# Rebuilding the expert stage of a one-core layer: bias by a matmul, a high slot per expert, low parts on VectorE

## What was changed

The experts are taken in the order 3, 4, 5, 6, 7, 0, 1, 2, which is that of their loads, and all loops over them are written out. Each has a slot of its own for the high part of its weights, in buffers that the Mamba block has done with. The bias enters PSUM by one more matmul for each expert: its moving operand holds the high parts of the 8 biases in rows 0 to 7 and the low parts in rows 32 to 39, its stationary operand selects the expert's row of both; these are made early in the attention stage. The bias load that broadcast 2 MB is gone, as are the bias additions on VectorE; ScalarE reads PSUM. Seven PSUM banks serve the experts. All low parts of the expert weights are taken by VectorE. Group 7 is written out: in it ScalarE makes the high part of the first expert between two Silus, and VectorE its low part ahead of the products with the decays. VectorE takes all four low parts of the last output projection's weights, two of which were GpSimd's, and the sum of squares over the partitions is taken behind the last output projection.

```diff
@@ tiles and slots
+        be_raw = sb("be_raw", [P, DM])
+        be_hl = sb("be_hl", [P, DM], F32R)
+        sel = sb("sel", [P, NE, P], F32R)
...
-        we_h = sb("we_high", [P, 2, KC, DM], F32R)
+        weg_h = sb("we_high_g", [P, 2, KC, DM], F32R)
+        wex_h = sb("we_high_x", [P, 2, KC, DM], F32R)
...
+        weo_h = wo_h[:, :, :].rearrange("p (s k) n -> p s k n", s=2)
+        wel_h = wo_l[:, :, :].rearrange("p (s k) n -> p s k n", s=2)
+        e_high = [(wex_h, weg_h, weo_h, wel_h)[p // 2][:, p % 2] for p in range(NE)]
@@ GpSimd
-            for q in range(2):
-                weights_low(NG - 1, q)
             group_rstd(NG - 1)
             rstd_of(2)
-            def expert_low(e, s):
-                pool.wait_ge(weh_ready, e * 2 + 1)
-                pool.tensor_tensor(we_l[:, bass.ds(e, 1), 0:2].rearrange("p o k n -> p (o k) n"),
-                                   we[:, bass.ds(e, 1), 0:2].rearrange("p o k n -> p (o k) n"),
-                                   we_h[:, s, 0:2], ALU.subtract).then_inc(wel_pool, 1)
...
@@ ScalarE
+            act.wait_ge(ld_be, 32)
+            act.activation(be_hl[0:BROWS, :], be_raw[0:BROWS, :], ACT.Copy).then_inc(be_high, 1)
...
                 for h in range(2):
                     silu(g + 2, h, xs)
+                    if last and h == 0:
+                        act.wait_ge(ld_we, 16 * (NE - SLOTS))
+                        act.wait_ge(proj_psum, NG * 2 + 4)
+                        expert_high(0)
...
+            expert_high(1)
             act.wait_ge(gate_psum, 2 * NG)
+            for p in (2, 3):
+                expert_high(p)
+            act.wait_ge(ld_we0, 16)
             act.wait_ge(o_psum, NG)
+            for p in (4, 5):
+                expert_high(p)
             act.wait_ge(xt_psum, 3)
             act.activation(x_h, ps[:, 6, :].rearrange("p (k n) -> p k n", k=KC), ACT.Copy).then_inc(x_parts, 1)
+            act.wait_ge(ld_we12, 32)
+            for p in (6, 7):
+                expert_high(p)
+            def relu(p, cols=slice(0, DM), h=0):
+                act.wait_ge(e_psum, p + h + 1)
+                if p >= 4:
+                    act.wait_ge(e_added, p - 3)
+                e = ORDER[p]
+                act.activation(re_[:, p % 4, cols], ps[:, E_BANK[p] + h, cols], ACT.Relu,
+                               scale=wsel[:, e:e + 1]).then_inc(r_ready, 1)
@@ VectorE
+            dve.tensor_copy(sel[0:BROWS], cst[0:BROWS, C_SEL:C_SEL + NE].unsqueeze(2).to_broadcast([BROWS, NE, P])
+                            ).then_inc(be_ready, 1)
+            dve.wait_ge(be_high, 1)
+            dve.tensor_tensor(be_hl[BLO:BROWS, :], be_raw[BLO:BROWS, :], be_hl[BLO:BROWS, :],
+                              ALU.subtract).then_inc(be_ready, 1)
...
+            def expert_low(p, hs=(0, 1)):
+                e = ORDER[p]
+                for h in hs:
+                    dve.wait_ge(weh_ready, p * 2 + h + 1)
+                    dve.tensor_tensor(we_l[:, e, 2 * h:2 * h + 2], we[:, e, 2 * h:2 * h + 2],
+                                      e_high[p][:, 2 * h:2 * h + 2], ALU.subtract).then_inc(wel_ready, 1)
...
+                if last:
+                    expert_low(0)
...
+            weights_low(NG - 1, 0, wol_last, 0)
             gated(NG - 1)
-            weights_low(NG - 1, 3)
+            weights_low(NG - 1, 1, wol_last, 1)
             operand_low(NG - 1)
+            for q in (2, 3):
+                weights_low(NG - 1, q, wol_last, q)
             sum_squares(NG - 1)
-            weights_low(NG - 1, 2)
             group_variance(NG - 1)
-            expert_low(0, 0)
             add_group(NG - 1)
             dve.wait_ge(o_added, NG)
             layer_norm(2)
-            expert_low(1, 1)
+            expert_low(1)
             dve.wait_ge(x_parts, 1)
+            dve.tensor_tensor(x_l, ps[:, 6, :].rearrange("p (k n) -> p k n", k=KC), x_h,
+                              ALU.subtract).then_inc(x_parts, 1)
             take_transposed(2, 6)
-            dve.wait_ge(xt_copied, 3)
-            dve.tensor_tensor(x_l, xT[:], x_h, ALU.subtract).then_inc(x_parts, 1)
+            expert_low(2)
...                                  # the gate's choice, unchanged
+            expert_low(3)
+            for p in range(4, NE):
+                expert_low(p)
+                add_expert(p - 4)
+            for p in range(4, NE - 1):
+                add_expert(p)
@@ TensorE
+            def expert(p, bank, cols=slice(0, DM), h=0):
+                e = ORDER[p]
+                if p >= 6:
+                    pe.wait_ge(r_ready, p - 5 + h)
+                pe.matmul(ps[:, bank, cols], sel[0:BROWS, e], be_hl[0:BROWS, cols], start=True, stop=False)
                 for n in range(3):
                     for k in range(KC):
                         if n == 0 and k % 2 == 0:
-                            pe.wait_ge(weh_ready, e * 2 + (k // 2 + 1))
+                            pe.wait_ge(weh_ready, p * 2 + k // 2 + 1)
                         if n == 2 and k % 2 == 0:
-                            pe.wait_ge((wel_pool, wel_dve)[k // 2], e + 1)
+                            pe.wait_ge(wel_ready, p * 2 + k // 2 + 1)
...
+            for p in range(1, NE - 1):
+                expert(p, E_BANK[p])
             for h in range(2):
-                expert(NE - 1, 1 + h, 1, cols=halves[h])
+                expert(NE - 1, E_BANK[NE - 1] + h, cols=halves[h], h=h)
```

More of the change, by code:

```diff
@@ L69 @@
 EPS = 1e-5
-C_ID, C_TRI, C_A, C_COMB, C_LT, C_END = 0, 128, 256, 384, 416, 480
+C_ID, C_TRI, C_A, C_COMB, C_LT, C_SEL, C_END = 0, 128, 256, 384, 416, 480, 488
+ORDER = (3, 4, 5, 6, 7, 0, 1, 2)
+BLO = 32
+BROWS = BLO + NE
+E_BANK = (0, 1, 2, 3, 4, 5, 0, 1)
 def build(nc, d):
@@ L139, in build @@
             wg = early.enter_context(nc.sbuf_tensor("wg", [P, GB, KC, P], F32))
+            wx = early.enter_context(nc.sbuf_tensor("wx", [P, GB, KC, P], F32))
             A = early.enter_context(nc.sbuf_tensor("arena_a", [P, 20480], F32))
@@ L213, in build @@
         ld_ctx = [sem(f"ld_ctx{t}") for t in range(4)]
-        ld_par, ld_wdt, ld_wx, ld_wg, ld_wo, ld_we, ld_be = map(
-            sem, ["ld_par", "ld_wdt", "ld_wx", "ld_wg", "ld_wo", "ld_we", "ld_be"])
+        ld_par, ld_wdt, ld_wx, ld_wg, ld_wo, ld_be = map(
+            sem, ["ld_par", "ld_wdt", "ld_wx", "ld_wg", "ld_wo", "ld_be"])
+        ld_we, ld_we0, ld_we12 = sem("ld_we"), sem("ld_we0"), sem("ld_we12")
+        be_high, be_ready, wol_last = sem("be_high"), sem("be_ready"), sem("wol_last")
         cs_stored, ld_cs, ld_csconst = sem("cs_stored"), sem("ld_cs"), sem("ld_csconst")
@@ L240, in build @@
         wol3_ready = sem("wol3_ready")
-        weh_ready, wel_pool, wel_dve, x_parts = map(sem, ["weh_ready", "wel_pool", "wel_dve", "x_parts"])
-        lg_psum, gate_step, e_psum, t_ready, r_ready, e_added = map(
-            sem, ["lg_psum", "gate_step", "e_psum", "t_ready", "r_ready", "e_added"])
+        weh_ready, wel_ready, x_parts = map(sem, ["weh_ready", "wel_ready", "x_parts"])
+        lg_psum, gate_step, e_psum, r_ready, e_added = map(
+            sem, ["lg_psum", "gate_step", "e_psum", "r_ready", "e_added"])
         halves = (slice(0, DM // 2), slice(DM // 2, DM))
@@ L265, in _ @@
             sp.dma_start(wv, d["wv"]).then_inc(ld_wv, 16)
+            sp.wait_ge(const_set, 1)
+            for at in (0, BLO):
+                sp.dma_start(be_raw[at:at + NE, :], d["be"]).then_inc(ld_be, 16)
             def stack(i, cols, n, first, count, same, done):
@@ L310, in _, with load_expert @@
             sp.dma_start(wg[:], d["wbc"][0]).then_inc(ld_wg, 16)
-            def load_expert(e):
-                sp.dma_start(we[:, e], d["we"][e]).then_inc(ld_we, 16)
+            def load_expert(e, done):
+                sp.dma_start(we[:, e], d["we"][e]).then_inc(done, 16)
             sp.wait_ge(v_psum, 4)
@@ L322, in _ @@
                     sp.dma_start(wx[:], d["wx"][0]).then_inc(ld_wx, 16)
-                load_expert(i)
+                load_expert(i, ld_we)
             sp.wait_ge(proj_psum, 2)
@@ L357, in reload @@
                                  ).then_inc(ld_wg, 16)
-            load_expert(0)
+            load_expert(0, ld_we0)
             reload(0, first=True)
@@ L364, in _ @@
             for e in range(1, SLOTS):
-                load_expert(e)
-            sp.wait_ge(proj_psum, NG * 2 + 4)
-            sp.dma_start(be_s, d["be"].to_broadcast([P, NE * DM])).then_inc(ld_be, 16)
+                load_expert(e, ld_we12)
             for h in range(2):
@@ L376, in _ @@
         def _(pool):
[L377 removed]
+            fills = [(be_raw[0:BROWS, :], 0.0), (neghalf, -0.5), (ones1, 1.0), (vw[:, :, :, HD:32], 1.0)]
             fills += [(kq[KROWS:KROWS + MROWS, s, 0:KCOLS], 1.0) for s in range(SLOTS)]
@@ L386, in _ @@
                     pool.wait_ge(const_set, n)
-                if n == 1:
+                if n == 2:
                     rstd_of(0)
@@ L588, in decays, with expert_high, group @@
```

(122 more changed lines are left out.)

6 lines of the change are left out of this document (1 added, 5 removed).

## What the kernel has to compute

```python
def mamba(h):                                   # 8 groups of 1024 features
    gate, xBC, dt = split(h @ in_proj_w.T)
    x, Bm, Cm = split(silu(causal_conv(xBC)))
    y = ssd(x, Bm, Cm, D, dt, dt_bias)
    yg = (y * silu(gate)).reshape(1, 128, 8, 1024)
    rstd = rsqrt(mean(yg**2, axis=-1) + 1e-5)
    return (yg * rstd).reshape(1, 128, 8192) * norm_w @ out_proj_w.T

def experts(x, W_gate, b_gate, W_e, b_e):       # W_e: 8 x 512 x 512
    logits = x @ W_gate + b_gate
    _, top_idx = top_k(logits, 2)
    y_all = relu(einsum('bsd,edh->bseh', x, W_e) + b_e)
    return take_along_axis(y_all, top_idx[..., None], axis=2).mean(axis=2)

x = x + attention(layernorm(x), ctx)
x = x + mamba(layernorm(x))
x = x + experts(layernorm(x))
```

## Where the time went without the edit

| what | value |
|---|---|
| time, median of 3 | 438.36 us (438.27 to 441.06) |
| span of the profiled execution | 440.3 us |
| PE busy over the span | 399.6 us (91%) |
| DVE, ACT, POOL busy | 331.9, 273.6, 138.6 us |
| last output projection, first matmul starts | 383.16 us |
| last expert: its matmuls end | 436.7 us |
| last addition to the residual ends | 438.2 us |
| matmuls of the experts (L1315), first starts | 400.57 us |

### Its profile

The page is one execution under the profiler, slowest core; times in us unless marked ns, Lnnn a source line. Parts: engine busy times, 40 slices in busy tenths (PEclk is TensorE's granted clock), DMA queues, the critical chain, the costliest instruction groups (busy, mean ns, idle before and its releaser), DMA issues.

```text
span 440.3 us, 8072 instructions
## 1 busy us (share of the span) xinstructions
PE 399.6 (91%) x2696; PEld 281.0 (64%) x2696; DVE 331.9 (75%) x544; ACT 273.6 (62%) x461; POOL 138.6 (31%) x91
## 2 busy tenths in 40 slices
PE   8999988999999799998997989999999999887694
PEld 3688222222222279896895978988788898645474
DVE  2565885888881169969779697878969787887897
ACT  1321874878777237796666867767796776742472
POOL 2400000000000000047264472844447283274651
PEclk9999998999999999999998999999999999998988
DMA  8712797844400005966555866587585753900000
GB/s 310 278 29 56 240 319 245 309 134 137 135 0 1 1 0 202 379 242 241 195 194 196 284 250 228 191 305 269 196 278 214 269 191 118 429 26 0 1 0 24
DMA packets 12268, 78.33 MB, mean 178 GB/s; under 512 B 3832, under 2 KB 5240, under 8 KB 7128
## 3 DMA queue, kind: packets, MB, share of 16 engines
q1 hardware_dynamic: 12248, 78.07, 50.0%
HBM read 73.76 MB, written 0.36 MB: 168 GB/s over the span
## 4 chain that ended last, share of the span: by engine, by line
PE 42%; DVE 23%; issue 14%; ACT 9%; DMA 5%; POOL 4%; SPq 2%; DVEq 1%; ACTq 0%; POOLq 0%
PE ps L1189 8%; PE ps L1059 6%; DVE arena_b L778 6%; PE ps L1025 5%; PE ps L1048 4%; DVE arena_b L818 4%; PE ps L1013 3%; PE ps L1315 3%; POOL arena_b L424 3%; PE ps L980 2%; PE ps L1222 2%; DVE arena_b L815 2%; DMA wo<-in_wout 2%; ACT L588 2%; DVE sqs L824 2%
## 5 line engine op out<-in xcount | busy, mean ns | idle before, releaser
L698 DVE TENSOR_REDUCE small<-ps 128x1 f32<-128x1024 f32 x64 | 76.9, 1222 | 22.4 <-PE ps L1025 20.6
L514 ACT ACTIVATE arena_a<-ps 128x512 f32<-128x512 f32 x128 | 68.6, 601 | 19.5 <-PE ps L1048 18.5
L430 POOL TENSOR_TENSOR wo_low<-wo,wo_high 128x1024 fp32r<-128x1024 f32 x23 | 61.5, 2688 | 33.8 <-ACT wo_high L564 33.8
L1189 PE MATMUL ps<-xT,wg 128*128 128x128 f32 x576 | 67.1, 275 | 0.0
L1189 PEld LDWEIGHTS ps<-xT,wg 128*128 128x128 f32 x576 | 65.7, 192 | 0.0
L1189 PE MATMUL ps<-xT,wx 128*128 128x128 f32 x512 | 59.2, 276 | 0.0
L1189 PEld LDWEIGHTS ps<-xT,wx 128*128 128x128 f32 x512 | 57.8, 192 | 1.2 <-issue 1.2
L778 DVE SCALAR_TENSOR_TENSOR arena_b<-arena_b,cpar 128x128 f32<-128x128 f32 x168 | 46.1, 346 | 0.0
L1048 PE MATMUL ps<-arena_b 98*128 98x512 bf16 x128 | 41.6, 386 | 2.7 <-ACT arena_b L496 0.7
L1025 PE MATMUL ps<-arena_b 96*128 96x512 bf16 x128 | 38.4, 382 | 2.5 <-DMA arena_b<-arena_b 2.5
L1048 PEld LDWEIGHTS ps<-arena_b 98*128 98x128 bf16 x128 | 12.0, 97 | 43.9 <-ACT arena_a L514 30.0
(11 more groups left out here) (137 smaller groups left out, 668.2 us busy)
## 6 DMA issues: line engine op xcount, KB each, us to landing
wx<-in_wx SPq DMA_DIRECT2D x8, 2048.0 KB, 7.8
wg<-in_wg SPq DMA_DIRECT2D x8, 2048.0 KB, 7.7
wo<-in_wout SPq DMA_DIRECT2D x8, 2048.0 KB, 7.7
we<-in_we SPq DMA_DIRECT2D x8, 1024.0 KB, 9.9
arena_a<-in_ctx SPq DMA_DIRECT2D x3, 1024.0 KB, 11.4
arena_b<-arena_b SPq DMA_DIRECT2D x42, 64.0 KB, 2.4
wg<-in_wbc SPq DMA_DIRECT2D x1, 2048.0 KB, 12.6
wo<-in_wbc SPq DMA_DIRECT2D x1, 2048.0 KB, 9.5
```

The source lines that it names most:

```text
L430: pool.tensor_tensor(wo_l[:, 2 * q:2 * q + 2], wo_v[:, 2 * q:2 * q + 2], wo_h[:, 2 * q:2 * q + 2], ALU.subtract).then_inc(wol_ready, 1)
L514: act.activation(pb[:, b % 8], ps[:, score_bank(s, b), :], ACT.Exp, scale=SCALE).then_inc(probs, 1)
L698: dve.tensor_reduce(mx[:, c:c + 1], ps[:, 2 * (c % 2):2 * (c % 2) + 2, :], AX.XY, ALU.max).then_inc(row_maxed, 1)
L1189: last = pe.matmul(ps[:, banks + b // HB, P * (b % HB):P * (b % HB) + P], w[:, b, k], xT[:, k], start=k == 0, stop=k == KC - 1)
```

## On the chip

Change in run time: -2.7%.

The kernel after takes 427.4 us (median of 4 runs, 426.6 to 430.9), the kernel before 439.3 us (median of 4, 438.3 to 441.1): a ratio of 0.973, 95% interval 0.968 to 0.978, or 11.9 us less. The span of the profiled execution is 426.3 us.

A forecast was written before the change was run, and what follows sets the result against it. It took VectorE and its waits, not TensorE, to bound the kernel from the last group on. An end 14.3 us earlier, less 0.8 in attention, nets 13.5: 438.4 to about 424.9, taken as 424.5 us, range 420.0 to 430.0.

The forecast's parts named there:

- the kernel before was bound by VectorE and its waits from the last group on, and not by TensorE: From the last group on: VectorE, held up beside GpSimd's low parts, and its waits bound the kernel before, not TensorE.
- taking the eight bias additions off VectorE, with more slots and banks, matters beside this: In the experts: TensorE waits for bias additions that free its banks; the change removes these from VectorE; no separate size.
- the first expert's operand comes about 4 us earlier: Behind the last normalization: the subtraction for the low operand, at 402.35 us before, starts about 4 us earlier, near 398.3.
- The two terms named for it: Scaling near 0.7 us instead of 2.55; next expert's low part 2.4 us for both halves instead of 3.37 for one.
- cost almost nothing in group 7: Group 7: the first expert's low part, 2 x 1.21 us, fits VectorE's 2.71 us wait for the decays, almost free.
- an expert takes TensorE 2.96 us: Experts: four matmuls every 0.91 us, so 13 an expert take 2.96 us, eight experts 23.7, with the gate 24.5.
- the selection and the bias parts cost 0.8 us in attention: Start of attention: the selection and bias parts that VectorE makes add about 0.8 us on the path.
- VectorE, with every low part, might starve TensorE and keep the clock near 0.75: Experts, rival: with group 7 delayed 5 us, experts take as long as before, about 443 us; slower by over 1%: 0.02.
- the expected 14.3 us behind the attention stage: Last group to end: the experts end near 422.4 us against 436.7 before, so the end is 14.3 us earlier.
- the two failed terms: Group 7's low part of the first expert at almost no cost, and TensorE's 2.96 us an expert.

## Review

### Why the prediction was right, and which terms of it were not

The forecast was 424.5 us, 420 to 430; the kernel took 427.4. The main cause of the measured gain is that GpSimd no longer subtracts beside VectorE. With nothing but the expert weights' low parts moved from GpSimd to VectorE, the kernel before takes 64.5 us from the start of group 7's convolution to the last addition, against 73.4 before and 62.6 with the whole change: 8.9 of 10.8 us. With the low parts of the first halves of seven experts' weights put back on GpSimd in the changed kernel it takes 67.6, so 5.0 us are lost and 5.7 stay. The gains of the two remedies overlap: the moved low parts alone give 8.9 us, the rest of the change with the seven halves left on GpSimd 5.7, both 10.8. (These are stretches of one profiled execution each.) The profiles show the hold-up in single rows: beside GpSimd's subtractions of about 2.4 us VectorE's scaling took 2.55 us, where it takes 0.55 alone, a low part 3.37 instead of 1.21, and an addition 2.84 instead of 0.69. TensorE's longer waits in that stage, 6.8 us in three, were for VectorE's bias additions, which came late by this; with only the low parts moved they were 1.6 us in four. The Trainium skill, page SBUF — State Buffer, section Who interferes with whom, states that VectorE's second read interface is the one GpSimd reads by, and that of two instructions that need it one waits for the whole of the other. The rows agree: the three grow by 2.0 to 2.2 us whatever their own length, which fits waiting out a GpSimd instruction and not running slower throughout, and a 64-element comparison went from 0.22 to 2.4 us just as a large one did. The scaling, which reads one large tile and two scalars, was held up like those that read two tiles.

Step by step:

- That the kernel before was bound by VectorE and its waits from the last group on, and not by TensorE: right. TensorE waited 2.63 us twice for a bias addition, and behind these waits the granted clock was down, 0.66 from 418 to 423 us and 0.68 from 433 to 438; four matmuls then took 2.07 us instead of 1.19. In the changed kernel TensorE does not stop from 395 to 415 us, and the clock stays at 1.00. That second part, the clock, was only in the prediction as a danger, but it is part of the gain: the eight matmuls from 419.25 to 422.72 us took 3.47 us, against 1.94 (1.03 + 0.91) at full clock.
- That taking the eight bias additions off VectorE, with more slots and banks, matters beside this: little as built. From the first expert's operand to the end the kernel before with the low parts moved takes 28.2 us, the changed one 27.9. VectorE's 3.47 us an expert set the pace in the first, TensorE's 3.35 in the second: what VectorE saved, TensorE paid with the bias matmuls. With those over 128 rows it is 2.95 us an expert and 24.9 us to the end. And with seven first halves left on GpSimd this part takes 29.9 us against 35.1 before, so there the rest of the change does matter. Bias, slots and banks were not taken apart.
- That the first expert's operand comes about 4 us earlier: measured from the start of group 7's convolution it came 403.04 - 364.81 less 396.24 - 361.56, or 3.55 us earlier. That this is near the forecast is in part luck. The two terms named for it, 1.85 us for the scaling and 0.97 for the low part, add up to 2.8 and not 4. From the start of the scaling to the end of the operand's subtraction the rows give 7.17 us before and 3.41 after, 3.8 less: 2.0 by the scaling, 1.0 by the low part, 0.7 because the copy of the transposed input now stands behind that subtraction. Ahead of the scaling two things nearly cancel. The first low part of an expert was said to cost almost nothing in group 7, since it fills a 2.71 us gap of VectorE. This step failed: it costs 1.8 us. The gap was VectorE's, but GpSimd was at work in it, in the kernel before too, from 371.51 to 374.02 us: its one-column power waited 2 us behind VectorE's subtraction, and its product for the skip term behind it slid into VectorE's next products, 4.21 us for four instead of 2.50. With the low part moved out of group 7 they took 2.50 again, the whole stretch 60.8 us, and the operand came 5.3 us earlier than before. Of these 5.3 us, 1.5 were gained ahead of the scaling, and the prediction had no term for them: the rows show there the two subtractions for the last output projection's operand, 4.34 us beside GpSimd's low parts and 2.37 without, against which stands what VectorE took over from GpSimd.
- That an expert takes TensorE 2.96 us: this term failed, and it is the larger one. It took 3.35 us. The bias matmul was priced like the others at 0.23 us from its start to the next, but it has 40 rows among matmuls of 128; its own step is 0.43 us, and the sets of four beside it take 0.1 us more each. With 128 rows, the added ones zero, an expert takes 2.95 us and the stretch is 3.0 us shorter. The Trainium skill, page TensorEngine Tiling (Array Packing), section Key Properties, states that changing the tiling mode drains the engine. The runs agree with a stop at each change of the number of rows; that 40 rows make another mode in this sense is an inference.
- That the selection and the bias parts cost 0.8 us in attention: too much. VectorE's first two steps for them take 0.68 us each, and from the last split of the keys to the step behind the first maxima (26.79 to 39.73 us before, 28.06 to 41.20 after, starts of the rows) the time grew by 0.2 us.
- That VectorE, with every low part, might starve TensorE and keep the clock near 0.75: it did not happen.

Of the expected 14.3 us behind the attention stage 10.8 were measured: less by the two failed terms, 1.8 and 3.0 us, and more by the 1.3 us by which the operand, without the loss in group 7, would have been ready earlier than forecast.

Not settled is why the loads of the output projection's weights are waited for 0.6 to 1.0 us in some executions and 3.6 to 4.6 in others. It occurs in kernels with and without the change, so it is not the cause of the difference in the stretch, but the median gain of 11.9 us may hold some of it, and part of how near the time came to the forecast may be luck of this kind.

### What to carry to other kernels

Before giving GpSimd a share of VectorE's work on large tiles, compare lengths of the same form with and without GpSimd beside it: here taking all of it back, though it gave VectorE 9.7 us more work, made the stretch from the first expert's operand to the end 6.9 us shorter. A gap of an engine is free only if what fills it holds up nobody else who works in it; look at the neighbour's rows too. A small matmul slipped into a stream may, as here, be cheaper with the same number of rows as the stream, filled up with zeros, and is to be priced by its measured step and that of its neighbours.

### What the runs showed of the hardware that was not expected

- A matmul of 40 rows and 512 columns between matmuls of 128 rows has a step of 0.43 us against 0.23, and costs its neighbours about 0.1 us on each side; with 128 rows both are gone.
- The instruction of GpSimd on one column takes 2.60 us instead of 0.55 when VectorE subtracts two tiles of 1024 columns beside it. It started 0.15 us behind the first subtraction and ended 0.4 us behind the second, so it did not get through between the two: the hold-up works both ways, and a small size did not protect it.
- After 2.99 us without a matmul, in the kernel with seven halves on GpSimd, the granted clock from 396 to 400 us was 0.52, near the lower of its two levels (1.2 and 2.4 GHz); it was 0.62 from 400 to 404 us and 1.00 behind that, with the first expert done at 1.9 us for four matmuls in between.
